# Two graph layers with experts: the copy of the rows to the output moved into the last experts' stage

### What does this kernel compute?

```python
x = x + _L0_gnn_ref(_layernorm(x), adj, ...)
x = x + _L0_ffn_ref(_layernorm(x)[None], ...)[0]
x = x + _L1_gnn_ref(_layernorm(x), adj, ...)
# the last layer, on x_flat = layernorm(x):
topk_vals, topk_idx = jax.lax.top_k(x_flat @ gate_w.T, 2)
comb = zeros((T, E)).at[arange(T)[:, None], topk_idx].add(softmax(topk_vals))
for e in range(E):
    h = gelu(x_flat @ w1[e].T + b1[e], approximate=False)
    y = h @ w2[e].T + b2[e]
    out = out + comb[:, e:e + 1] * y
return x + out
```

### Which lines change?

`copy_out` and its stage are removed. The second experts' stage is given the output, and there SyncE, when it has issued all its loads, waits until all 59 scatters have landed, issues the same copy, and waits for it. The wait for the last loads of the pairs now counts the loads of each slot exactly (30 and 29, where both counts were 29).

```diff
-def copy_out(nc, x, out):
-    with ExitStack() as ctx:
-        stored = Stage(nc, ctx, "copy").sem("stored")
-        with nc.Block() as block:
-            @block.sync
-            def _(sp):
-                row = lambda v: v.rearrange("n d -> (n d)").rearrange("(p m) -> p m", p=P)
-                sp.dma_start(row(out), row(x[0:N, :])).then_inc(stored, 16)
-                sp.wait_ge(stored, 16)
...
-def experts(nc, a, bank, name, w, H, r, acc, pairs):
+def experts(nc, a, bank, name, w, H, r, acc, pairs, out=None):
...
-        bias_gated = s.sem("b_out_gated")
+        bias_gated, copied = s.sem("b_out_gated"), s.sem("rows_copied")
...
                 tiles(sp, S, load_pairs, head=4 * E)
                 w.loaded(sp)
                 for slot in range(2):
-                    sp.wait_ge(pairs_in[slot], S // 2 * 16)
+                    sp.wait_ge(pairs_in[slot], (S + 1 - slot) // 2 * 16)
+                if out is not None:
+                    row = lambda v: v.rearrange("n d -> (n d)").rearrange("(p m) -> p m", p=P)
+                    sp.wait_ge(scattered, S * 16)
+                    sp.dma_start(row(out), row(acc[0:N, :])).then_inc(copied, 16)
+                    sp.wait_ge(copied, 16)
...
-            experts(nc, a, bank, "ffn1", w, H1, r, a["x3"], a["pairs"][1])
-        copy_out(nc, a["x3"], out)
+            experts(nc, a, bank, "ffn1", w, H1, r, a["x3"], a["pairs"][1], out)
```

### Where does the old version spend its time?

How to read it: one execution, slowest core, us unless ns; L and a number is a source line. 1 busy time by engine, 2 the same in 40 slices (tenths; PEclk the granted TensorE clock), 3 DMA queues, 4 the chain that set the end, 5 groups by cost and what they waited for, 6 DMA issues and landing times. The chain is left out here.

```text
span 1790.2 us, 36369 instructions
## 1 busy us (share of the span) xinstructions
PE 1557.0 (87%) x9216; PEld 1295.2 (72%) x9216; DVE 1032.8 (58%) x3475; ACT 621.3 (35%) x1399; POOL 822.7 (46%) x1578
## 2 busy tenths in 40 slices
PE   5899999999999984799999808999738899999994
PEld 5788888888888873688887704555428898888894
DVE  5456666666666654455565435677645556666642
ACT  2323333333333321132222223111115465555562
POOL 0033333333333423567676602777734454445451
PEclk9999999999999996899999958999959999999997
DMA  5043333333333413633233274778437422222223
GB/s 184 11 155 133 133 132 132 132 132 132 136 139 139 132 41 121 183 48 53 47 49 51 46 221 103 155 158 161 86 108 198 102 38 36 37 35 35 35 36 93
DMA packets 186808, 183.38 MB, mean 102 GB/s; under 512 B 116507, under 2 KB 171673, under 8 KB 183241
## 3 DMA queue, kind: packets, MB, share of 16 engines
q1 hardware_dynamic: 153096, 123.95, 24.2%
q0 software_dynamic: 25984, 31.06, 10.4%
q10 hardware_dynamic: 7680, 27.84, 4.0%
HBM read 108.41 MB, written 55.65 MB: 92 GB/s over the span
## 5 line engine op out<-in xcount | busy, mean ns | idle before, releaser
L1074 PE MATMUL bank<-ffn_w_in_parts,ffn_x_t 128*128 128x512 f32 x1416 | 366.9, 408 | 1.7 <-DVE ffn_w_in_parts L1207 1.4
L1074 PEld LDWEIGHTS bank<-ffn_w_in_parts,ffn_x_t 128*128 128x128 f32 x1416 | 265.1, 195 | 56.8 <-DVE ffn_w_in_parts L1207 4.7
L1098 PE MATMUL bank<-ffn_w_out_parts,ffn_hidden_t 128*128 128x256 f32 x2124 | 288.3, 291 | 15.8 <-DVE ffn_hidden_t L1197 15.7
L1098 PEld LDWEIGHTS bank<-ffn_w_out_parts,ffn_hidden_t 128*128 128x128 f32 x2124 | 266.5, 194 | 20.3 <-issue 14.5
L825 PE MATMUL bank<-h_t,attn_h_tile 128*128 128x512 f32 (+1 forms) x1092 | 259.5, 387 | 4.0 <-POOL attn_h_tile L663 4.0
L871 PE MATMUL bank<-support,attn_probs_t 128*128 128x512 f32 x650 | 248.2, 414 | 1.6 <-DVE attn_probs_t L720 1.6
L825 PEld LDWEIGHTS bank<-h_t,attn_h_tile 128*128 128x128 f32 x1092 | 193.7, 189 | 42.3 <-issue 4.2
L1038 POOL DMA_INDIRECT x<-ffn_y,ffn_dst x118 | 198.7, 1684 | 52.1 <-issue 50.0
L701 ACT CAST attn_probs_t<-bank 128x512 fp32r<-128x512 f32 (+1 forms) x182 | 98.6, 556 | 331.6 <-PE bank L840 331.6
L1391 PE MATMUL bank<-normed_parts,nbr_adj_t 128*128 128x512 f16 x676 | 166.3, 390 | 53.5 <-DVE normed_parts L1543 53.5
L720 DVE TENSOR_TENSOR attn_probs_t<-bank,attn_probs_t 128x512 fp32r<-128x512 f32 (+1 forms) x182 | 116.5, 652 | 155.1 <-ACT attn_probs_t L701 155.1
(11 more groups left out here) (270 smaller groups left out, 2332.1 us busy)
## 6 DMA issues: line engine op xcount, KB each, us to landing
adj_tile<-in_adj SPq DMA_DIRECT2D x25, 1663.5 KB, 6.9
mask<-attn_mask ACTq DMA_DIRECT2D x26, 832.0 KB, 3.4
w_w_in<-in_w SPq DMA_DIRECT2D x7, 1024.0 KB, 6.0
w_w_in<-in_w_t SPq DMA_DIRECT2D x7, 1024.0 KB, 6.0
w_w_out<-in_w_t SPq DMA_DIRECT2D x7, 1024.0 KB, 9.4
w_w_out<-in_w SPq DMA_DIRECT2D x7, 512.0 KB, 7.0
x<-attn_x_out SPq DMA_DIRECT2D x26, 128.0 KB, 1.7
xn<-attn_x_normed SPq DMA_DIRECT2D x26, 128.0 KB, 2.1
```

Source lines behind the costliest of these rows:

```text
L1074: ins = pe.matmul(bank[2 + 2 * slot + b][:, :], XT[:, slot, xp, k, :], WIP[:, wp, k, b * CH:(b + 1) * CH], start=n == 0 and k == 0, stop=n ...
L1098: ins = pe.matmul(bank[7][:, 0:D], HTT[:, hp, k, :], WOP[:, wp, k, :], start=n == 0 and k == 0, stop=n == 2 and k == KH - 1)
```

### How long did it take before?

| what | value |
|---|---|
| median of 3 runs | 1792.74 us (1786.15 to 1796.02) |
| the profiled execution, its own time | 1791.93 us |
| its span, first to last instruction | 1790.2 us |
| mean granted TensorE clock, share of full speed | 0.939 |
| TensorE busy | 1557.0 us, 87% of the span |
| VectorE busy | 1032.8 us, 58% |
| GpSimd busy | 822.7 us, 46% |
| ScalarE busy | 621.3 us, 35% |
| bytes moved by DMA | 183.38 MB, mean 102 GB/s |

### What happened to the run time?

About level: a run takes 0.33% less time than it did.

The kernel after the change took 1785.58 us in the median of 18 runs (1780.44 to 1793.43); the kernel before, run beside it, 1791.93 us in the median of 18 (1786.15 to 1799.35). The ratio is 0.9967, with a 95% interval from 0.9951 to 0.9982. Of 1791.93 us that is 5.9 us less, between 3.2 and 8.8. The change is clear of the noise, and small.

What follows compares the result with a forecast made beforehand. The prediction took the serial last 21 us of the 1790.2 us span as setting the end. Its terms, -3.3 + 1.0 = -2.3 us, took 1792.7 to 1790.4 us, range 1786.0 to 1794.8.

Steps and rivals of the forecast that it cites:

- The earlier start of the copy: Between last scatter's landing and copy's issue: 3.5 us shrink to an estimated 0.2 us, so the copy starts about 3.3 us earlier.
- three barriers of stage ends: Between last scatter and copy: SyncE met the other engines at three such barriers, 1.2 us of waiting in all.
- the wait of 0.5 us at the copy's block: Between last scatter and copy: SyncE met the other engines once more at the copy's block, 0.5 us.
- Its 0.2 us from the landing to the issue of the copy: After the change SyncE already waits on the scatters' count when the last lands; estimated 0.2 us to the copy's issue.
- What comes back behind the copy: After the copy's landing: two stage ends instead of one, the second estimated at 1.0 us from the old 1.1 us tail.
- The copy's own time: The copy to the output, issue to landing: bytes and form stay, so 12.8 us stay.
- The way in which it could have ended slower: Copy runs among the last scatter's late writes, taking 1.5 times 12.8 us: 1796.8 us; slower by over 0.5% got 0.03.
- the change would stay within 0.5%: Whole kernel: time within 0.5% of before, chance 0.93; faster by over 0.5% 0.04, slower by over 0.5% 0.03.
- its gain might drown in the spread of the runs: Whole kernel: three runs of before spread over 9.9 us, four times the gain, so the measured median may hide it.

### Why the prediction had the direction right and the size too small

**The main cause.** The copy no longer waits for the end of the experts' block and the two stage ends behind it (each the clearing of a stage's semaphores and a barrier of all engines). The largest part of that wait was GpSimd's drain, the instruction with which it ends the block: 2.1 us in which no other engine worked, between the landing of the last scatter (GpSimd's last transfer, which adds products onto the stored rows) and the copy. The drain left out of the kernel before brought the copy's issue 2.28 us closer to the last scatter (7.25 to 4.97); the drain left out of the changed kernel gained nothing (3.62 and 3.82); the drain put back ahead of the copy there took 2.30 us back (5.92). Some 0.2 us of the 2.28, of the 2.30, and of the 3.63 us by which the change moved the copy's issue, are the last scatter's own landing, which came 3.6 to 3.8 us behind its issue. The rest of the 3.63 us, about 1.3 us, is barriers, stage ends and the entry of the copy's block, of which a part comes back behind the copy.

**The earlier start of the copy: right.** The prediction had 3.3 us, and the traces show 3.63 (7.25 to 3.62 us behind the last scatter). It named the block's end, two stage ends and a block's entry as the contents, with only barriers of 0.4 to 0.5 us as rows for them. One of its three barriers of stage ends, and the wait of 0.5 us at the copy's block, lie behind the copy (that block's barrier passes at 1789.7), so that only some 0.8 of the 3.5 us had a row. Its 0.2 us from the landing to the issue of the copy had none; the trace has about 0.1. It did not say what the larger part was; the drain stands in the view of the line that opens the block, and in none of the rows that the prediction read.

**What comes back behind the copy: the step that failed.** The prediction took 1.0 us for the second stage end, nearly the whole old tail of 1.1 us from the copy's landing to the end. The tail grew by some 0.3 us only, from 1.1 to 1.4 or 1.5. The old tail was 0.6 to 0.7 us of a block's end and 0.4 of one stage end; the new one is 0.3 us of a block's end and 1.0 of two stage ends. So the second stage end added about 0.6 us, and the block's end became about 0.3 shorter, for a reason that no run shows. Moving one stage end alone, that of the weights, to the other side of the copy brought the copy's issue forward by 0.35 us, with the tail 0.5 longer. With 0.3 for this term the sum would have been 3.0 us. The drain comes back not at all, since behind the change it runs beside the copy's first 2.1 us.

**The copy's own time: taken as fixed.** It was 12.8 us before and 12.1 us after, which is 0.7 us of the 4.1 by which the spans differ. In the changed kernel without the drain, with the same place of the copy, it was 12.6 us; in the other kernels that were traced 12.4 and 12.8. These are single values with a spread of 0.7 us, and nothing shows that the change caused it.

**The way in which it could have ended slower** was a copy that runs among the last scatter's late writes and takes half as long again. It did not happen: issued as soon as the scatters were counted, it took 12.1 and 12.6 us.

**The size of the whole.** The prediction was 1790.4 us, 2.3 us less, between 1786.0 and 1794.8. The median was 1785.58, just under the range; the measured ratio of 0.9967, taken from the 1792.74 us that the prediction started from, gives 1786.8, inside it. The time fell by 5.9 us, with an interval from 3.2 to 8.8. The last stretch in the traces accounts for 4.0 us (21.2 to 17.2 from the last scatter's issue to the end), which the interval holds. But 0.9 of these are the last scatter's landing and the copy's own time, which differ between executions; what the traces show of the change itself is about 3.1 us, at the interval's lower end. The rest, 1.9 to 2.8 us, is not explained: what lies ahead of the last scatter varied by 7.5 us between the profiled executions of the six kernels, so that a shift of this size there can't be told from chance. The kernel before itself took 1790.10 us in the median of 29 later runs, 1.8 less than in the comparison. The changed kernel without the drain, whose tail is like that of the changed one, took 1785.20 us beside these, a ratio of 0.9972 (0.9955 to 0.9990), which agrees with 3.1 us as well as with 5.9. The granted TensorE clock of a whole run was 0.944 on the mean of the 18 runs after and 0.942 on that of the 29 runs before; a part of that is the shorter idle tail, where it is at 0.50, the lower level of 1.2 GHz (1773 to 1777 us before), and whether the rest made time, no run shows. That the change would stay within 0.5% was right, and that its gain might drown in the spread of the runs was not, with 18 runs on each side.

### What carries over to other kernels?

Work that needs only a count of transfers is best put ahead of a block's end, on that count: the block's end brings in every engine's drain, and here GpSimd's was 2.1 us of a gap of 3.5 us. A serial gap between two stages should be split by the view of the line that opens the block, which lists the sequencers' drains and barriers; the timeline shows it as empty, and the waits show only the barriers. And a tail is not the price of its last part: price a stage end by the difference of two cases, not by the whole of what is left at the end.

### What did the runs show of the hardware that was not expected?

GpSimd's drain takes 2.1 us when the engine has nothing left that the profile shows: before the change its last instruction, the issue of the scatter, ended at 1770.58, its wait for the scatters was over at 1772.8, and the drain at 1772.9 still took 2.1 us. SyncE's drain in the same place took 7 ns, and in the kernel with the added drain, the block's own drain right behind it took 40 ns. The Trainium skill, "PSUM — Partial Sum Buffer", section "Engine vs sequencer instructions", says that a drain waits for its engine to go fully idle. VectorE's drain in this block agrees: it starts at 1767.7, takes 526 ns, and so ends with that engine's last work (1767.72, 0.48 us). What in GpSimd is still busy during its 2.1 us, no run shows.

At the ends of two other stages it is longer. The view of the line that opens the attention's block, in the kernel after:

```profile
L599 PEldq DRAIN  x1: 268/268/268, 675.9 to 675.9; - x1
...
L599 DVEq DRAIN  x1: 17/17/17, 681.9 to 681.9; - x1
...
L599 POOLq DRAIN  x1: 4308/4308/4308, 682.5 to 682.5; - x1
L599 SPq EVENT_SEMAPHORE  x1: 17/17/17, 687.0 to 687.0; - x1
```

The other engines have drained by 681.9, and SyncE passes the barrier at 687.0, when GpSimd's drain of 4.3 us has ended. The second graph layer's block shows the same, 4317 ns from 1312.4. No run has taken these two out.
